# Roped attentions on one core: separate buffers for cosine and sine terms, another order of GpSimd's sums at the opening, and 128-wide products for folded key weights

**Profiler page.** How to read it: one execution, slowest core, us unless ns; L and a number is a source line. 1 busy time by engine, 2 the same in 40 slices (tenths; PEclk the granted TensorE clock), 3 DMA queues, 4 the chain that set the end, 5 groups by cost and what they waited for, 6 DMA issues and landing times. The chain is left out here.

```text
span 2680.5 us, 35741 instructions
## 1 busy us (share of the span) xinstructions
PE 2425.7 (90%) x13205; PEld 1932.9 (72%) x13205; DVE 1647.9 (61%) x2821; ACT 1087.8 (41%) x1962; POOL 983.7 (37%) x728
## 2 busy tenths in 40 slices
PE   7999997998989999997998868799669999979986
PEld 6899976886866689986886544456338899867872
DVE  5677726664236677744997954433652777537776
ACT  3566622433323366653443422112113666523432
POOL 2455513442437655522552880000000555324430
PEclk9999998999999999998998978899879999989997
DMA  7412221222332211142332620021023121322320
GB/s 259 159 80 79 92 73 36 69 56 59 94 138 87 95 61 67 64 148 71 113 104 96 197 92 16 31 69 48 16 119 137 48 79 64 125 98 95 94 74 16
DMA packets 85701, 235.52 MB, mean 88 GB/s; under 512 B 8771, under 2 KB 26691, under 8 KB 77232
## 3 DMA queue, kind: packets, MB, share of 16 engines
q1 hardware_dynamic: 75328, 186.82, 21.2%
q0 software_dynamic: 10224, 46.69, 5.2%
HBM read 211.43 MB, written 22.05 MB: 87 GB/s over the span
## 5 line engine op out<-in xcount | busy, mean ns | idle before, releaser
L2601 POOL TENSOR_TENSOR arena<-arena 128x1024 f32<-128x1024 f32 x192 | 363.9, 1895 | 816.1 <-DVE arena L2010 816.1
L730 PE MATMUL bank<-arena_r 128*128 128x256 f32 (+1 forms) x2707 | 437.0, 306 | 4.0 <-POOL arena_r L2665 2.5
L730 PEld LDWEIGHTS bank<-arena_r 128*128 128x128 f32 x2707 | 361.3, 190 | 26.9 <-issue 5.3
L1429 ACT ACTIVATE arena_r<-bank 128x512 fp32r<-128x512 f32 x446 | 262.9, 594 | 225.1 <-PE bank L899 174.5
L1429 ACT ACTIVATE arena<-banks 128x512 f32<-128x512 f32 (+2 forms) x276 | 157.2, 570 | 361.5 <-PE banks L1160 95.7
L2113 DVE TENSOR_TENSOR arena_r<-bank,arena_r 128x512 fp32r<-128x512 f32 x384 | 263.6, 687 | 38.7 <-ACT arena_r L1429 37.9
L730 PE MATMUL banks<-arena_r,kv_r 128*128 128x512 f32 x768 | 257.8, 416 | 1.3 <-DVE arena L2066 1.3
L730 PE MATMUL banks<-arena_r 128*128 128x512 f32 (+1 forms) x909 | 235.3, 397 | 20.5 <-POOL arena_r L2665 10.7
L1452 ACT ACTIVATE arena<-banks,arena 128x1024 f32<-128x1024 f32 x192 | 214.4, 1117 | 75.0 <-DVE arena L2006 75.0
L2006 DVE TENSOR_REDUCE arena<-banks 128x1 f32<-128x1024 f32 x192 | 234.7, 1222 | 5.0 <-PE banks L730 1.0
L899 PE MATMUL bank<-const,arena 128*128 128x128 f32 x1536 | 229.5, 273 | 5.1 <-DVE kvT_r L2001 2.4
(11 more groups left out here) (276 smaller groups left out, 4457.4 us busy)
## 6 DMA issues: line engine op xcount, KB each, us to landing
arena_r<-kvx SPq DMA_DIRECT2D x32, 1024.0 KB, 5.1
kvx<-arena_r SPq DMA_DIRECT2D x8, 2048.0 KB, 6.3
wo<-in_o_a SPq DMA_DIRECT2D x64, 256.0 KB, 2.6
wq_pair<-in_o_x SPq DMA_DIRECT2D x48, 320.0 KB, 4.0
wq_pair<-in_q_x SPq DMA_DIRECT2D x16, 704.0 KB, 4.1
wq_pair<-in_q_x SPq DMA_DIRECT2D x8, 1216.0 KB, 5.7
arena<-in_q_x SPq DMA_DIRECT2D x8, 1216.0 KB, 5.3
wq_pair<-in_rows_f POOLq DMA_DIRECT2D x16, 576.0 KB, 4.2
```

Of the source, the lines that this page charges most:

```text
L730: m = pe.matmul(out, w, a, start=start and n == 0, stop=stop and n == len(parts) - 1)
L1429: act.activation(out, in_, ACT.Copy).then_inc(sem(name), 1)
L2601: pool.tensor_tensor(probs[n % 4], probs[n % 4], xinv[n % 4].broadcast_to([P, LK]), ALU.mult).then_inc(sem("normed_x"), 1)
```

**Old kernel.**

- time, median of 3 runs: 2693.56 us (2689.8 to 2697.88)
- profiled execution, its own time: 2682.32 us
- its span: 2680.5 us
- TensorE busy: 2425.7 us, 90%
- VectorE busy: 1647.9 us, 61%
- ScalarE busy: 1087.8 us, 41%
- GpSimd busy: 983.7 us, 37%
- mean granted TensorE clock: 0.952

**Task.**

```python
# x0, x3: per head h; the kernel folds Wq, w_kc_q, W_qr and W_kr of a head into one query weight
q_big = einsum('bshk,hkq->bshq', (hidden_q @ Wq.T).reshape(b, s, H, K), w_kc_q)   # K = 128, q = 384
q_r = einsum('bshq,hqr->bhsr', q_big, W_qr)                                       # r = 64
k_r = einsum('bld,hdr->bhlr', kv_rope, W_kr)
scores = einsum('bhsr,bhlr->bhsl', q_r, k_r)

# a0, a1, a3: 128 plain and 64 rotated dimensions per head (in a3 all heads share one rotated key)
def rope(x):  x1, x2 = halves(x);  return x * cos + concat(-x2, x1) * sin
scores = (q_plain @ k_plain.T + rope(q_rot) @ rope(k_rot).T) * scale
out = softmax(scores) @ v @ Wo
```

**Change tried.** The cosine terms go straight into `kk` and `rq`, where GpSimd adds the sine terms in place; the sine terms of keys and of queries have a buffer each (`sine_k`, `sine_q`). VectorE waits only for GpSimd's last sum of the same kind. A query's cosine terms are written in two instructions of 64 rows instead of one of 128. GpSimd makes the low parts of head 1's query and key weights between sum 0 and sum 1. In `middle` the two heads' products share 128 weight columns and 256 moving columns, six products becoming three; the unwanted off-diagonal 64 rows meet zero rows of the padded W_kr in `narrow`, which now reads all 128 rows, as does x1's `rank_weights`.

```diff
...
     return h // 2 + 2 if st == "a3" else 2 * (h // 2) + 2
 
 
+def same_kind(st, r):
+
+    return max([i + 1 for i in range(r) if ROPES[st][i][0] == ROPES[st][r][0]], default=0)
+
+
 def chunk_at(st, h, ahead):
 
     n = PRE[st] + 3 + ahead + (h if st != "a3" else h // 2)
...
         cT = carve(T)
         wpre = arena[:, at[0]:at[0] + T]
         oT = arena[:, at[0] + T:at[0] + 2 * T]
-        part2 = carve(T)
+        sine_q = carve(T)
         kk = [carve(T) for _ in range(2)]
         c_hi, c_lo, o_hi, o_lo, cq_lo = [carve_r(T) for _ in range(5)]
         assert at[0] <= turned_at
...
         wk_hi, wk_lo = carve_r(P), carve_r(P)
         wo_hi, wo_lo = carve_r(512), carve_r(512)
         rq = [[carve(T) for _ in range(2)] for _ in range(2)]
-        part1 = carve(T)
-        junk = part1
+        sine_k = carve(T)
+        junk = sine_k
         assert at[0] <= probs_at
         at[0] = probs_at
         xa_hi = carve_r(KT * T).rearrange("p (k t) -> p k t", k=KT)
...
 
             def folded(st):
 
+
                 xi, ci = XL.index(st), int(st == "x3")
                 h0, c0, p1, p2 = H * xi, H * ci, (H // 2 + H) * ci, (H // 2 + 2 * H) * ci
 
                 def middle(i):
                     w = wx_pair[i % 2]
                     pe.wait_ge(sem(f"wx_in{i % 2}"), 16 * (12 * ci + i // 2 + 1))
-                    for j in range(2):
-                        for q in range(3):
-                            m = pe.matmul(bank[3][0:R, j * P:(j + 1) * P],
-                                          w[:, 1792 + (3 * j + q) * R:1792 + (3 * j + q + 1) * R],
-                                          w[:, 1024 + (3 * j + q) * P:1024 + (3 * j + q + 1) * P],
-                                          start=q == 0, stop=q == 2)
+                    for q in range(3):
+                        m = pe.matmul(bank[3][:, 0:256], w[:, 1792 + q * P:1792 + (q + 1) * P],
+                                      w[:, 1024 + q * 256:1024 + (q + 1) * 256], start=q == 0, stop=q == 2)
                     m.then_inc(sem("first_ready"), 1)
 
                 def narrow(i):
                     w = wx_pair[i % 2]
                     pe.wait_ge(sem("first_got"), p1 + i + 1)
                     for j in range(2):
-                        m = pe.matmul(bank[3][:, 256 + j * P:256 + (j + 1) * P], mt[0:R, j * P:(j + 1) * P],
-                                      w[0:R, 2176 + j * P:2176 + (j + 1) * P], start=True, stop=True)
+                        m = pe.matmul(bank[3][:, 256 + j * P:256 + (j + 1) * P], mt[:, j * P:(j + 1) * P],
+                                      w[:, 2176 + j * P:2176 + (j + 1) * P], start=True, stop=True)
                     m.then_inc(sem("second_ready"), 1)
 
                 def whole(i):
...
                     if h:
                         pe.wait_ge(sem("wf_hi"), h0 + h)
                     for t in range(QT):
-                        m = pe.matmul(bank[5][:, t * P:(t + 1) * P], w[0:R, 896 + t * P:896 + (t + 1) * P],
-                                      w[0:R, 1280:1408], start=True, stop=True)
+                        m = pe.matmul(bank[5][:, t * P:(t + 1) * P], w[:, 896 + t * P:896 + (t + 1) * P],
+                                      w[:, 1280:1408], start=True, stop=True)
                     m.then_inc(sem("wf_ready"), 1)
 
                 def query(h):
...
                     act.wait_ge(sem("first_ready"), p1 + i + 1)
                     if i:
                         act.wait_ge(sem("second_ready"), p2 + i)
-                    copy(mt[0:R, :], bank[3][0:R, 0:256], "first_got")
+                    copy(mt, bank[3][:, 0:256], "first_got")
 
                 def narrow(i):
                     act.wait_ge(sem("second_ready"), p2 + i + 1)
...
 
                 def rope(r, b=1):
 
+
+                    kind, p = ROPES[st][r]
                     dve.wait_ge(sem("qr_ready"), r0 + r + 1)
-                    if r:
-                        dve.wait_ge(sem("kr_got"), r0 + r)
-                    times(part1, slice(0, P), bank[b], slice(0, P), cos)
+                    if same_kind(st, r):
+                        dve.wait_ge(sem("kr_got"), r0 + same_kind(st, r))
+                    if kind == "k":
+                        times(kk[p % 2], slice(0, P), bank[b], slice(0, P), cos)
+                    else:
+                        for i, rows in enumerate((slice(0, R), slice(R, P))):
+                            times(rq[p % 2][i], rows, bank[b], rows, cos)
                     for o in (0, 64):
                         low, high = slice(o, o + 32), slice(o + 32, o + 64)
-                        times(part2, high, bank[b], low, sin)
-                        m = times(part2, low, bank[b], high, sin)
+                        to = sine_k if kind == "k" else sine_q
+                        times(to, high, bank[b], low, sin)
+                        m = times(to, low, bank[b], high, sin)
                     m.then_inc(sem("qr_got"), 1)
 
                 def normal_latent():
...
                     kind, p = ROPES[st][r]
                     pool.wait_ge(sem("qr_got"), r0 + r + 1)
                     if kind == "k":
-                        pool.tensor_tensor(kk[p % 2], part1, part2, ALU.add).then_inc(sem("kr_got"), 1)
+                        pool.tensor_tensor(kk[p % 2], kk[p % 2], sine_k, ALU.add).then_inc(sem("kr_got"), 1)
                     else:
-                        a, b = slice(0, R), slice(R, P)
-                        then(pool.tensor_tensor(rq[p % 2][0][a, :], part1[a, :], part2[a, :], ALU.add))
-                        pool.tensor_tensor(rq[p % 2][1][b, :], part1[b, :], part2[b, :], ALU.add
-                                           ).then_inc(sem("kr_got"), 1)
+                        (qa, qb), a, b = rq[p % 2], slice(0, R), slice(R, P)
+                        then(pool.tensor_tensor(qa[a, :], qa[a, :], sine_q[a, :], ALU.add))
+                        pool.tensor_tensor(qb[b, :], qb[b, :], sine_q[b, :], ALU.add).then_inc(sem("kr_got"), 1)
                         pool.wait_ge(sem("kr_got"), r0 + r + 1)
 
                 if raw_parts(st):
...
                 if st == "a1":
                     roped_low(st, SLOTS + 1)
                 rope(0)
+                query_weights(st, 1)
+                key_weights(st, 1)
                 rope(1)
                 for h in range(H):
                     if h >= 2:
                         output_weights(st, h - 1)
-                    if h + 1 < H:
+                    if 0 < h < H - 1:
                         query_weights(st, h + 1)
                         key_weights(st, h + 1)
                     n = chunk_at(st, h, 0)
...
         for i in range(0, H, 2):
             hs = (i, i + 1)
             parts = [Wq[h * P:(h + 1) * P] for h in hs]
-            parts += [tiles(kcq[h].T) for h in hs]
-            parts += [tiles(Wqr[h]) for h in hs]
-            parts += [pad_rows(Wkr[h].T, P) for h in hs]
+            parts += [tiles(np.concatenate([kcq[h].T for h in hs], axis=1)), tiles(np.concatenate([Wqr[h] for h in hs], axis=1))]
+            parts += [np.pad(Wkr[h].T, ((R * j, R * (1 - j)), (0, 0))) for j, h in enumerate(hs)]
             queries.append(side_by_side(*parts))
     for h in range(H):
         outs.append(side_by_side(kckv[h], Wo[:, h * P:(h + 1) * P].T))
```

**After the run.** Faster: a run takes 0.97% less time than it did.

The kernel went from 2695.73 us (median of 6 runs) to 2671.78 us (median of 6), ratio 0.9903, 95% interval 0.9884 to 0.9922: 24 us faster, and outside the range that was given.

A forecast was written before the change was run, and what follows sets the result against it. TensorE was taken to bound the kernel, held up at the openings of a0 and a3. Openings -6 and -5.5, `middle` -1.5, sixth instruction +4.5 and +2.5 gave -6 us: 2687 us, range 2677 to 2697 us.

The forecast's parts named there:

- the term for the folded products: `middle` halves its products but doubles their columns: about 0.1 us less for each of 16 pairs, 1 to 2 us in all.
- The openings: Start of a0 and a3: low parts between the sums let query 1 start earlier, gaining 6 and 5.5 us; a1 nothing.
- VectorE's sixth instruction: Each query's rotation costs VectorE 0.70 us more: 4 to 5 us in a1, perhaps 2 to 3 in a3, slack in a0.
- The sum: Whole kernel: -6 - 5.5 - 1.5 + 4.5 + 2.5 = -6 us, so 2687 us.

**Why the prediction was wrong.**

The main cause of the 24 us is that TensorE no longer changes between products of 64 rows or 64 columns and products of 128 by 128. With the folded products alone changed, the kernel took 2676.36 us against 2698.26 (ratio 0.992, interval 0.9898 to 0.9942), 21.9 us less; with the attentions' openings and rotations alone changed, 2694.61 us (ratio 0.9982, 0.9957 to 1.0006), no clear difference.

- **The failed step: the term for the folded products.** The prediction counted products and columns in `middle`, expected 0.1 us for each of 16 pairs of heads and nothing for `narrow` and for x1, whose products stay as many and as long: 1 to 2 us in all. In the loop a pair of heads of x0 went from 9.82 to 9.07 us, and a head of x1 from 8.49 to 8.09 us. With seven such pairs in x0 and in x3 and 16 heads in x1 that is, as an estimate, 14 x 0.75 + 16 x 0.40 = 16.9 us; by the ends of these loops the traces show 5.0, 4.8 and 6.3 us. The number of products had little to do with it: with `middle` in twelve records of full width again, where the changed kernel has six, the pair took 9.12 us. And with nothing but x1's products put back to 64 rows, a head took 8.49 us again.
- **What the prediction did not look at.** The cost stood in the trace of before, in the weight loads' own rows: a 64-row load waited 0.76 us in x1 and started only with its product, where the 128-row loads after the change start 0.43 us ahead. The products' rows, which the prediction read, show only their duration, 1.52 us for twelve, and not that the load before them could not run ahead. The Trainium skill says it in TensorEngine Tiling (Array Packing), Tiling Modes, Key Properties: "Changing tiling mode (not just tile) drains the TensorE". The trace agrees, if a product of 64 rows or 64 columns runs in a tiling mode of its own, which no row names. It prices the change here: 0.40 us for one excursion to 64 rows in x1, and 9.82 - 9.12 = 0.70 us for two in a pair of x0, one to 64 columns and one to 64 rows. The Trainium skill's page TensorE: Matmul & The Clock Gate, Step-by-step, says that the row count does not matter to the time of a weight load. The trace agrees with that too, with a load every 0.11 us at 64 rows and at 128; what the row count changed is when the first load of the group could start.
- **The openings were right.** Expected were 6 us in a0, 5.5 in a3 and none in a1. Up to the first score product a0 takes 5.8 us less, a3 6.0 us less and a1 0.2 us more. In a0 query 1 starts 4.1 us earlier (5.0 were expected) and needs 1.7 us less up to the score product (up to 1.3 expected), in a3 4.4 and 1.6 us; the granted clock of that stretch went from 0.58 to 1.00 in both.
- **VectorE's sixth instruction was right in a1.** Expected were 4.5 us in a1, 2.5 in a3 and nothing in a0; after the openings a1 lost 5.9, a3 4.2 and a0 0.3 us. In a1 the loss comes as forecast, 0.7 us in each of seven heads, 4.8 us in all; with the cosine terms of a query in one instruction again a1 took 218.79 us in place of 225.09. The last 1.0 us, after the last head's transposes, is there in that kernel as well. The premise was not quite right: VectorE does idle in a1, 0.70 us in each head for ScalarE's exponentials, but between two steps of its own, and this hid nothing.
- **In a3 the size came near by luck.** The instruction showed once, early, where TensorE waited 2.12 us for VectorE in place of 1.36. Then TensorE ran for some 3 us at a granted clock of 0.50 (1.2 GHz), where before it had 1.00 (2.4 GHz), and from there to the last head's transposes the stage took 166.9 us (166.8 before). The last stretch took 12.5 us at 0.72 (10.6 at 1.00). A kernel with five instructions and the folded products alone lost as much in a3: 204.2 us after its opening, against 203.6 in the changed kernel and 199.4 before. So most of a3's loss goes with the clock, and that the instruction caused this is not shown.
- **The sum.** With 16.9 us in place of 1.5 and the measured openings and losses, -5.8 - 6.0 + 0.2 + 5.9 + 4.2 + 0.3 - 16.9 = -18.1 us. The measured medians differ by 24 us, by the interval about 21 to 31. The three to thirteen us beyond the sum are not explained; the scatter of the clock in stages of the same code (x2: 146 us at a granted 0.80, 155 at 0.75) is of that size, but nothing shows that it favours one of the kernels. The folded products alone, 21.9 us (by the interval 16 to 28), leave room for the 16.9 us and for more. That x3 shows only 3.2 us from norm to norm comes from its end: 4.8 us were gained up to some 30 us before it, and 1.6 us are lost in the rest, where TensorE waits 0.37 and 1.15 us for VectorE.

**What to carry to other kernels.**

Price a product on TensorE by its neighbours, not by its own columns alone. In this kernel a group of 64-row or 64-column products among full ones stopped the weight loads from running ahead at both of its ends, for 0.3 to 0.4 us a group. Padding with zeros to 128 by 128, or putting two such products side by side, took that away. Look for it in the rows of the weight loads: a load that starts at the same moment as its product has been held up. And where two engines are both nearly full, as in a1 (TensorE busy 95% and VectorE 88% of the time after the opening), an instruction added to the one was paid in full in seven heads. In a3's long middle, where VectorE was busy 70%, the same instruction cost nothing.

**What the runs showed of the hardware.**

- The price of leaving the 128 x 128 shape and coming back was 0.40 us in x1 (six records of 64 rows), the same to 0.01 us in two kernels that have the 64-row products, and zero rows cost nothing: the six records take 0.58 us up to the next product with 128 rows (836.06 to 836.64), and 0.86 us with 64 (846.68 to 847.54).
- Moving half the columns in twice the records cost 0.15 us of `middle` (1.26 against 1.11 us), of which 0.05 us showed in the pair's period.
